# A census of node ids moved ahead of the first sort, in the preparation of a four-layer graph network

## The diff under test

In DVE's program the first sort moves from ahead of the census to behind it; the running sums stay behind both. In PE's program the turns of the first sort move behind the counting matmuls. The semaphores, the buffers and the sizes are the same.

```diff
@@ PE
-                sort_turns(0)
-
                 for n in range(4):
                     pe.matmul(double[n // 2][:, (n % 2) * 512:(n % 2 + 1) * 512], zeros16[:, 0:P], zeros16[:],
                               start=True, stop=True)
                 ...
                     mm.then_inc(counted, 1)
+                sort_turns(0)
                 pe.wait_ge(bias_made, 1)
                 pe.wait_ge(earlier_made, 2)
@@ DVE
-                dve.wait_ge(keys_in, 16)
-                dve.wait_ge(signs_made, 2)
-                sort(0, place_id)
-
                 dve.wait_ge(edges_in, 16)
                 for n, (field, shift) in enumerate(FIELDS):
                 ...
                     last.then_inc(onehots, 1)
+                dve.wait_ge(keys_in, 16)
+                dve.wait_ge(signs_made, 2)
+                sort(0, place_id)
+
                 dve.wait_ge(counted, TILES)
```

## The program it belongs to

```python
edge_index = jnp.stack([src, dst])
x = _layernorm(x + _L0_gnn_ref(x, src, dst, edge_weight, weight, bias))   # weighted sum of x[src] @ W over the edges of dst
x = _layernorm(x + _L1_gnn_ref(x, edge_index, W, b))                      # two hops, edge weights from node degrees
x = _layernorm(x + _L2_gnn_ref(x, edge_index, ...))                       # max, min, mean, std per dst, then two linear maps
x = _layernorm(x + _L3_gnn_ref(x, edge_index, W_l, W_r, b))               # mean over neighbours, relu
```

## Baseline

| what | value |
|---|---|
| median of three runs | 4778.07 us |
| the profiled execution, its own time | 4775.82 us |
| its span in the trace | 4774.1 us |
| granted TensorE clock, mean | 0.839 of full speed |
| PE / DVE / ACT / POOL busy | 70% / 64% / 44% / 51% |

### Profiler output for the unedited kernel

The page is one execution under the profiler, slowest core; times in us unless marked ns, Lnnn a source line. Parts: engine busy times, 40 slices in busy tenths (PEclk is TensorE's granted clock), DMA queues, the critical chain, the costliest instruction groups (busy, mean ns, idle before and its releaser), DMA issues. The chain is left out here.

```text
span 4774.1 us, 57375 instructions
## 1 busy us (share of the span) xinstructions
PE 3344.7 (70%) x14088; PEld 2026.0 (42%) x14088; DVE 3064.0 (64%) x11638; ACT 2112.2 (44%) x6647; POOL 2415.4 (51%) x2180
## 2 busy tenths in 40 slices
PE   3961188888857677448888886999999996434433
PEld 2750043443423333225555554556556554333332
DVE  8876099999954444438777776777777774322222
ACT  0000077777745545436666664555555553111111
POOL 2770165555438888633333333533443324777777
PEclk6985599999979888768888887999999997555555
DMA  9509966666665555496666663443443433333332
GB/s 319 145 3 7 44 178 187 192 187 182 194 111 129 125 125 129 91 100 155 154 155 155 155 152 111 121 116 106 117 118 105 116 106 84 90 89 96 92 97 66
DMA packets 901835, 597.17 MB, mean 125 GB/s; under 512 B 243579, under 2 KB 797363, under 8 KB 900606
## 3 DMA queue, kind: packets, MB, share of 16 engines
q1 hardware_dynamic: 788606, 481.97, 44.2%
q0 software_dynamic: 112896, 111.55, 11.6%
HBM read 377.97 MB, written 274.49 MB: 137 GB/s over the span
## 5 line engine op out<-in xcount | busy, mean ns | idle before, releaser
L177 POOL DMA_INDIRECT vd<-v_all,hop_id x196 | 302.6, 1544 | 542.2 <-DMA vd<-v_all 496.2
L172 POOL DMA_INDIRECT y1d<-y_all,own_id x196 | 197.8, 1009 | 556.6 <-PE bank L1767 428.2
L172 POOL DMA_INDIRECT xd<-nodes,first_recs x196 | 197.0, 1005 | 466.1 <-PE bank L1116 209.7
L809 PE MATMUL double<-xt,center 128*128 128x512 f32 x392 | 229.8, 671 | 288.0 <-DMA xt<-in_x_turned_dram 248.9
L836 ACT ACTIVATE sq<-double,b_c_col 128x512 f32<-128x512 f32 x196 | 131.9, 673 | 593.8 <-PE double L812 593.8
L2048 DVE TENSOR_TENSOR_SCAN agg<-keep_row,agg,bank 128x512 f32<-128x512 f32 x49 | 62.7, 1280 | 503.3 <-PE bank L1990 503.3
L1990 PE MATMUL bank<-ident,y2s 128*128 128x128 f32 x196 | 54.2, 432 | 438.2 <-DMA y2s<-y_all,y_id 438.2
L177 POOL DMA_INDIRECT ud<-u_all,hop_id x196 | 304.0, 1551 | 87.7 <-issue 59.4
L956 ACT ACTIVATE y_std_sb<-y_moments_sb,eps_col 128x4 f32<-128x4 f32 (+1 forms) x294 | 81.3, 292 | 600.3 <-DVE y_moments_sb L951 600.0
L869 ACT ACTIVATE d_rows<-z,d_shift,d_rstd 128x128 f32<-128x128 f32 x784 | 320.8, 481 | 3.2 <-DVE d_shift L925 3.2
L876 DVE SCALAR_TENSOR_TENSOR z<-spread,b_c_col,double 128x512 f32<-128x512 f32 x196 | 144.5, 737 | 258.3 <-ACT spread L841 258.0
(11 more groups left out here) (381 smaller groups left out, 9846.3 us busy)
## 6 DMA issues: line engine op xcount, KB each, us to landing
nodes<-in_x_wide_dram SPq DMA_DIRECT2D x8, 6468.0 KB, 92.1
xt<-in_x_turned_dram SPq DMA_DIRECT2D x196, 256.0 KB, 4.7
keep_row<-keep_line SPq DMA_DIRECT2D x196, 256.0 KB, 4.0
out_dram<-d_rows SPq DMA_DIRECT2D x196, 256.0 KB, 4.2
y_all<-y_out SPq DMA_DIRECT2D x147, 256.0 KB, 3.0
w_row<-w_line SPq DMA_DIRECT2D x49, 256.0 KB, 4.9
u_all<-u_out SPq DMA_DIRECT2D x49, 256.0 KB
u_all<-loc_u_out SPq DMA_DIRECT2D x49, 256.0 KB
```

The source lines that it names most:

```text
L172: return pool.indirect_dma_start(out=to, out_offset=None, in_=table, in_offset=bass.IndirectOffsetOnAxis(ap=idx, axis=0), bounds_check=bou ...
L177: return pool.indirect_dma_start(out=to, out_offset=None, in_=table, in_offset=bass.IndirectOffsetOnAxis(ap=idx, axis=0), compute_op=ALU.a ...
L809: pe.matmul(a, center[:], xt[:, j % 3], start=True, stop=True)
```

## A guess before measuring

A chain of transfers was taken to end the preparation; with the census in it, census, sort, gathers and stores reach 812 us against 570, +241 us, less about 5 us: 5014 us predicted, between 4985 and 5030 us.

## Measured

The edit cost 4.8% of the run time.

With the change the kernel takes 5005.63 us (median of 8 runs, 5001.50 to 5015.76), against 4776.08 us (median of 8) for the kernel before. The ratio is 1.0482, with a 95% interval from 1.047 to 1.0493: 229.5 us slower.

The account below looks back on a forecast made before the run.

Parts of the forecast that it names:

- The gathers start only on the sort's ids, and the stores only on the last record: Preparation: gathers can start only when the first sort has given ids; the position store follows the last gather of records.
- The census must wait for TensorE's weight preparation, to about 33 us: Start of the preparation: counting matmuls must follow TensorE's weight preparation, which is over at about 33 us.
- Census 218 us: First long term of the changed preparation: the census, placed ahead of the sort, runs from about 33 to 251 us.
- Sort 91 us to the first gather: Second term: the first sort, behind the census, takes about 91 us until the first gather at 342 us.
- Gathers 263 us: Third term: GpSimd's gathers and the last landing take 263 us, to 605 us.
- Stores and barrier 207 us: Last term: the position store, the small stores behind it and the barrier take 207 us, to 812 us.
- About 5 us off, as GpSimd and most DMA no longer run beside the census, and little won at TensorE's pace: Census: about 5 us less without GpSimd and most DMA beside it; VectorE waits for TensorE in only 26 us.
- the uncorrected sum: End of the preparation before the 5 us allowance: census, sort, gathers, stores and barrier reach 812 us, against 570 before.
- Most DMA off the census's back: Census: in its new place it has most DMA traffic off its back, part of the reason for taking off about 5 us.
- The later phases get the same work: Phases behind the preparation: the change leaves their work the same.
- The way to the other side, faster gathers: Gathers speed up beside idle VectorE; undoing the loss needs 1.33 to about 0.1 us each; faster by over 0.2%: chance 0.01.

## Looking back

### Why the prediction was right

The kernel got slower because the census moved from a place where it cost nothing into the chain that ends the preparation. Before, the chain was: first sort (to 100.8 us), gathers of the edge records by GpSimd (to 363 us), stores of one value of each record, of the positions and of three lists (to 570 us). The census, 219 us of one-hot comparisons and counting matmuls, ran beside the gathers, and its positions were ready at 344.7 us, 18 us ahead of the records. Now the chain is census, sort, gathers, stores, and beside the gathers the other engines stand nearly idle. The phase behind the preparation starts 228.4 us later (798.6 us instead of 570.2): the census adds 212.3 us, and 26 us more are a wait ahead of it, since its matmuls come only behind TensorE's weight preparation, beside which the first sort had run before (first exchange at 11.1 us); 5 us came back in the sort and 5 us in the gathers. Two runs that count 16 further tiles show it: in the changed order everything up to the last record moved by 17 us (16 of them in the census itself, the rest in its start), and in the old order the time stayed (ratio 1.0005, 0.9996 to 1.0014).

Point by point, each as the prediction put it and as the trace of the kernel after has it:

- *The gathers start only on the sort's ids, and the stores only on the last record.* Right. The hand-overs lie at 247.4, 334.4, 591.8 and 798.6 us.
- *The census must wait for TensorE's weight preparation, to about 33 us.* Right in kind: the first counting matmul is at 35.1 us, since the wiping of PSUM stands ahead of it. VectorE waited 25.2 us there.
- *Census 218 us.* It took 212.3 us. A pair of tiles takes VectorE about 1.84 us where it had taken 1.91 to 2.08 us beside the gathers, and TensorE sets the pace at 1.06 us a tile. Ahead of that steady pace about 4 us went to a meeting with GpSimd (below): from 36.69 us on, 12 comparisons took 6.53 us, where 8 take 1.84 us later.
- *Sort 91 us to the first gather.* It took 87.0 us. The 4 us are the same meeting: before, GpSimd's split of the biases fell into the sort, and now it falls into the census.
- *Gathers 263 us.* They took 257.4 us, against 262.4 before, as one gather's mean went from 1028 to 1003 ns without the census beside it: 25 ns in each of 196, 4.9 us.
- *Stores and barrier 207 us.* They took 206.8 us.
- *About 5 us off, as GpSimd and most DMA no longer run beside the census, and little won at TensorE's pace.* Too small: the terms came out 13 us under the uncorrected sum (798.6 against 812 us). This is the term that was mis-sized, and it is why 5014 us was forecast and 5005.6 measured. The 13 us are 6 in the census, 4 in the sort and 6 in the gathers, less 2 for the later start. The allowance was a round guess. Its largest missing part is the census's pace: 16 counting matmuls (a pair of tiles) came every 2.11 us instead of 2.21 us, 10 us over 98 pairs. About 4 us of that were lost again in the meeting with GpSimd, which only changed place, from the sort to the census. A further 2 us or so are not contention but the granted clock: the old order's census began at 0.50 of full speed (105 to 110 us, matmuls of 421 ns against 273 later), and its first 80 matmuls took 12.9 us, where 80 take 11.1 us later.
- *Most DMA off the census's back.* Wrong. Beside the moved census the DMA engines carried 211 GB/s, and 101 GB/s beside the old one (105 to 325 us). It did no harm: the pace was the same, 380 counting matmuls in 50 us beside 329 GB/s (50 to 100 us) and 382 beside 1 GB/s (190 to 240 us).
- *The later phases get the same work.* Right, 4201 us against 4203.
- *The way to the other side, faster gathers.* They did get faster, by 5 us in 263, and the instruction's shortest record stayed at 992 ns.

A second fact makes the loss larger than it has to be. The sync engine goes through its program in order, and the position store stands behind the wait for the records. In the old order positions ready at 344.7 us waited until 363.7 us, 19 us; in the changed order positions ready at 356 us wait until 592 us. With the store put ahead of that wait, the changed order was only 143.5 us over the kernel before on a second chip, instead of about 228 (an estimate: 245.1 us measured there with the 16 further tiles, less their 17.5 us), and the second sort ended the stage, at 689.6 us. With the same move in the old order the kernel took 29.2 us less than the kernel before (ratio 0.9944, 0.9931 to 0.9958): 20 us by the earlier issue, and 9 us in the stores themselves, whose cause is open. The loss with the store early in both orders is 4888.7 - 4716.1 = 172.6 us.

### What to carry to other kernels

Before work is moved, find which engine is idle in its old place and in its new one, and what in the new place waits for what stands behind it: here 219 us of VectorE and TensorE work lay free beside 263 us of GpSimd's gathers, and moved ahead of the sort that feeds those gathers it cost its whole length, and 26 us of waiting for its own input besides. A stage's hand-overs can be added like a bill, and a small addition of work (16 tiles, 17 us) tells whether a stretch is on the chain: it appears in the end time or it does not. Look also at the order of waits in the engine that only issues transfers, since results can lie ready behind a wait that has nothing to do with them (19 us in one order, 236 us in the other).

### What the runs showed of the hardware

Some VectorE instructions ended only when GpSimd's element work beside them did. Here are GpSimd's and VectorE's timelines of the kernel before, 35 to 43 us (start, length):

```profile
35.59 2.25 POOL L393 TENSOR_TENSOR bias_rest<-bias_row,bias_part 1x1024 f32<-1x1024 f32 x1
37.90 1.18 POOL L390 CAST bias_part<-bias_rest 1x1024 bf16<-1x1024 f32 x1
39.16 2.25 POOL L393 TENSOR_TENSOR bias_rest<-bias_rest,bias_part 1x1024 f32<-1x1024 f32 x1
41.47 1.18 POOL L390 CAST bias_part<-bias_rest 1x1024 bf16<-1x1024 f32 x1
```

```profile
38.22 1.01 DVE L612 TENSOR_TENSOR sorting<-sorting 128x128 f32<-128x128 f32 x1
39.15 0.28 DVE L613 TENSOR_TENSOR sorting<-sorting 128x128 f32<-128x128 f32 x1
39.46 2.09 DVE L612 TENSOR_TENSOR sorting<-sorting 128x128 f32<-128x128 f32 x1
41.48 0.28 DVE L613 TENSOR_TENSOR sorting<-sorting 128x128 f32<-128x128 f32 x1
41.79 1.00 DVE L612 TENSOR_TENSOR sorting<-sorting 128x128 f32<-128x128 f32 x1
```

An exchange that takes 0.29 us otherwise took 2.09 us, and it ended at 41.55 us, just behind GpSimd's operation from 39.16 to 41.41 us. Four such exchanges (0.89, 1.01, 2.09 and 1.00 us) cost 3.8 us, beside GpSimd work on a single partition (1x1024); each ended about 0.15 us behind one of GpSimd's operations, a cast or a subtraction. The operations of L613, the other half of each exchange, kept their 0.28 us between them. The Trainium skill, in "SBUF — State Buffer", section "Who interferes with whom", has it that a VectorE instruction with two SBUF inputs contends with a GpSimd instruction that reads SBUF. With that rule the trace agrees: the stretched exchanges read two inputs from SBUF (the on-chip memory), and GpSimd's subtractions and casts read it too. In the changed order the bias split meets the census instead, and the longest one-hot comparison took 2.141 us, against a median of 0.310. Four comparisons 256 wide were stretched there (0.74, 1.05, 2.14 and 1.05 us), each ending 0.1 us behind an operation of GpSimd, while those 392 wide kept 0.31 us. A comparison reads one tensor and one number per partition, so these four do not rest on the rule of two inputs; what held them was not isolated.

The stores that end the preparation move 2.10 MB in 207 us.

```profile
DMA packets 125946, 2.12 MB, mean 10 GB/s; under 512 B 125560, under 2 KB 125944, under 8 KB 125944
```

That is the kernel before from 363 to 570 us: 125,560 of the packets are under 512 bytes, and the mean is 10 GB/s, where the loads of 50 to 100 us ran at 335 GB/s. So the small pieces set the time and not the bytes: 207 us / 125,946 = 1.6 ns each over all DMA engines. The 25,088 pieces of four bytes landed 58.9 us after their issue, 2.3 ns each; an estimate for the pieces of 16 bytes, from the 148 us that are left, is 1.5 ns. The Trainium skill says in "DMA: Bandwidth & Descriptors", section "Rules for kernel authors", that a strided last dimension lowers to one descriptor per element; `w_line` takes every fourth value of the records, and its 25,088 four-byte elements fit the count, with 100,352 pieces of 16 bytes of `aux` (together 125,440). The time of these stores also differed between chips, 207 and 183.5 us, while the gathers of the old order agreed within 1 us (262.4 us to the end of the record wait on the first chip, 262.7 us on the second).
